# Another order for the statistics, norms and first key weights at the start of a transformer block on eight cores

**Profiler page.** One profiled execution on the slowest core, in us unless ns is written; L12 is line 12 of the kernel. 1 busy time (PEld: TensorE's weight loads), 2 busy tenths in 40 slices (PEclk: granted clock), 3 DMA queues, 4 the chain that ended last, 5 costly groups with the idle time before them and its releaser, 6 DMA issues.

```text
span 354.8 us, 5274 instructions; the slowest of 8 cores (353.7 to 354.8 us)
## 1 busy us (share of the span) xinstructions
PE 345.0 (97%) x1980; PEld 299.8 (85%) x1980; DVE 261.9 (74%) x562; ACT 159.0 (45%) x334; POOL 92.7 (26%) x80
## 2 busy tenths in 40 slices
PE   7899999999999999999999999999999999999993
PEld 6888889889888898889888898898888978978872
DVE  6865495989762677866879678767797578778983
ACT  2485572447262352663442636443626345333320
POOL 4362840244221042412240412242401201211001
PEclk9999999999999999999999999999999999999998
DMA  6997285221962021222130011330110300920001
GB/s 189 317 259 220 92 264 151 59 75 46 262 194 78 2 78 32 69 63 87 60 91 0 30 61 59 91 89 1 36 54 2 89 0 15 262 84 0 0 2 59
DMA packets 9097, 32.13 MB, mean 91 GB/s; under 512 B 1136, under 2 KB 1264, under 8 KB 8304
## 3 DMA queue, kind: packets, MB, share of 16 engines
q1 hardware_dynamic: 9072, 31.79, 30.6%
HBM read 31.26 MB, written 0.52 MB: 90 GB/s over the span
## 4 chain that ended last, share of the span: by engine, by line
PE 91%; DVE 3%; DMA 2%; ACT 1%; issue 1%; SPq 0%; POOLq 0%; POOL 0%; DVEq 0%
PE score L1115 12%; PE accum L1115 12%; PE score L1191 9%; PE accum L1141 9%; PE accum L1127 6%; PE tp L1257 4%; PE tp L1209 4%; PE score L1397 4%; PE accum L1300 3%; PE tp L1300 3%; DMA raw_v<-wv 2%; PE tp L1259 2%; PE accum L1230 2%; PE accum L1425 2%; PE accum L1169 2%; PE score L1230 2%
## 5 line engine op out<-in xcount | busy, mean ns | idle before, releaser
L608 POOL TENSOR_TENSOR w_kqo<-raw_kqo,w_kqo 128x512 fp32r<-128x512 f32 x16 | 20.8, 1297 | 143.7 <-ACT w_kqo L685 143.7
L745 ACT ACTIVATE probs<-score,small 128x512 f32<-128x512 f32 x48 | 32.8, 687 | 55.5 <-DVE small L944 39.4
L1115 PE MATMUL score<-tokens,w_kqo 128*128 128x512 f32 x192 | 47.5, 396 | 0.0
L1115 PE MATMUL accum<-tokens,w_kqo 128*128 128x512 f32 x192 | 46.3, 390 | 0.0
L1115 PEld LDWEIGHTS accum<-tokens,w_kqo 128*128 128x128 f32 x192 | 36.0, 188 | 7.6
L1115 PEld LDWEIGHTS score<-tokens,w_kqo 128*128 128x128 f32 x192 | 35.1, 188 | 6.9
L598 POOL TENSOR_TENSOR w_kqo<-raw_kqo,w_kqo 128x1024 fp32r<-128x1024 f32 x14 | 33.6, 2398 | 13.4 <-ACT w_kqo L681 13.4
L1191 PE MATMUL score<-keys,qt 128*128 128x512 f32 x144 | 36.5, 396 | 0.3 <-DVE qt L838 0.2
L1141 PE MATMUL accum<-w_v,tokens 128*128 128x512 f32 x144 | 33.5, 391 | 0.0
L1191 PEld LDWEIGHTS score<-keys,qt 128*128 128x128 f32 x144 | 26.2, 188 | 6.7 <-DVE qt L838 0.7
L1141 PEld LDWEIGHTS accum<-w_v,tokens 128*128 128x128 f32 x144 | 26.8, 188 | 5.5
(11 more groups left out here) (165 smaller groups left out, 750.3 us busy)
## 6 DMA issues: line engine op xcount, KB each, us to landing
raw_kqo<-wkqo SPq DMA_DIRECT2D x14, 512.0 KB, 4.3
ternary_f<-w SPq DMA_DIRECT2D x2, 2816.0 KB, 13.7
raw_kqo<-wkqo SPq DMA_DIRECT2D x18, 256.0 KB, 2.9
raw_v<-wv SPq DMA_DIRECT2D x7, 512.0 KB, 4.2
ternary_f<-x SPq DMA_DIRECT2D x8, 256.0 KB, 7.9
ternary_f<-w SPq DMA_DIRECT2D x1, 1536.0 KB, 11.7
tokens_f<-w SPq DMA_DIRECT2D x1, 1536.0 KB, 9.7
ternary_f<-w SPq DMA_DIRECT2D x1, 1280.0 KB, 8.9
```

Source lines behind the costliest of these rows:

```text
L608: nc.gpsimd.tensor_tensor(w_kqo[:, n % 2, 1, 2 * D:3 * D], raw_kqo[:, 2 * D:3 * D], f32(w_kqo[:, n % 2, 0, 2 * D:3 * D]), ALU.subtract).th ...
L745: nc.scalar.activation(probs[:, PLACES[n]:PLACES[n] + HALF], score[n][:, :], ACT.Exp, bias=negmax[:, t:t + 1], scale=1.0 if n == 1 else -1 ...
L1115: ins = nc.tensor.matmul(bank(op)[:, :], w_kqo[:, head % 2, a, c * E:(c + 1) * E], xnt[:, b, c, half_of(half)], start=(c == 0 and n == 0), ...
```

**Old kernel.**

- time, median of 3: 356.71 us (356.49 to 356.99)
- profiled execution: 356.66 us, its span 354.8 us (slowest core; the eight 353.7 to 354.8)
- TensorE busy: 345.0 us, 97%
- VectorE busy: 261.9 us, 74%
- ScalarE busy: 159.0 us, 45%
- GpSimd busy: 92.7 us, 26%
- chain that ended last: TensorE 91%, VectorE 3%, DMA 2%, ScalarE 1%
- GpSimd 128x512 subtraction (L608): mean 1297 ns
- granted TensorE clock, mean of a core: 0.995 to 0.998

**Computes.**

```python
def ref(x, W_Q, W_K, W_V, W_O):          # x 2x1024x512, 16 heads of 128, float32
    q, k, v = (einsum('bsd,hed->bhse', x, W) for W in (W_Q, W_K, W_V))
    scores = where(causal, -1e9, einsum('bhse,bhme->bhsm', q, k) / sqrt(128))
    z = einsum('bhsm,bhme->bhse', softmax(scores), v)
    return einsum('bhse,hde->bsd', z, W_O)
x = x + layernorm(attention(layernorm(x)))
x = x + layernorm(ternary_ffn(layernorm(x)))   # w1, w3, w2 cut to -s, 0, s; silu(h1) * h3
```

**Change tried.** The list of norms moves tile 7 from ScalarE to VectorE. VectorE takes the statistics of tiles 4, 5, 6 and 7 in a row, before `x_lo(3)`, then norms 6 and 7, then does `x_lo(4)` ahead of the first values' low part. The low part of the first key weights moves from VectorE to GpSimd, ahead of the 1/sqrt of tiles 4 and 5. ScalarE copies the first values' high part and rounds the query weights before it norms tiles 4 and 5. In the first values of tiles 1 to 3 the product with the weights' low part comes second and that with the tokens' low part third. TensorE transposes tile 7 behind the first of four chunks of the first keys.

```diff
--- before.py
+++ after.py
@@ -60,7 +60,7 @@
 EARLY = (("V", 0, 0), ("V", 0, 1), ("K", 0, 0), ("Q", 0, 0), ("K", 0, 1))
 
 
-VECTOR_NORMS, SCALAR_NORMS = (0, 1, 2, 3, 6), (4, 5, 7)
+VECTOR_NORMS, SCALAR_NORMS = (0, 1, 2, 3, 6, 7), (4, 5)
 
 VARIANCES = ((0, 1), (1, 1), (2, 1), (3, 1), (4, 2), (6, 2))
 
@@ -618,7 +618,14 @@
                 nc.gpsimd.tensor_tensor(w_v[:, pair % 2, 1, :], raw_v[:, :], f32(w_v[:, pair % 2, 0, :]), ALU.subtract
                                         ).then_inc(s_v, 1)
 
+            def first_k_lo():
+                pool.wait_ge(s_kq0_hi, 1)
+                nc.gpsimd.tensor_tensor(w_kqo[:, 0, 1, 0:D], raw_kqo[:, 0:D], f32(w_kqo[:, 0, 0, 0:D]), ALU.subtract
+                                        ).then_inc(s_k0, 1)
+
             for n, count in VARIANCES:
+                if n == 4:
+                    first_k_lo()
                 x_rstd_of(n, count)
                 for k in range(n, n + count):
                     if k in SCALAR_NORMS:
@@ -718,13 +725,11 @@
             first_v_hi(1)
             x_hi(3)
             first_kq_hi(0)
+            result_hi(("V", 0, 0))
+            first_kq_hi(1)
             x_norm(4)
             x_norm(5)
-            result_hi(("V", 0, 0))
-            x_norm(7)
-            x_hi(4)
-            first_kq_hi(1)
-            for n in range(5, KT):
+            for n in range(4, KT):
                 x_hi(n)
             kq_hi(1)
             result_hi(("V", 0, 1))
@@ -821,11 +826,6 @@
                 nc.vector.tensor_tensor(w_v[:, 0, 1, v_half(half)], raw_v[:, v_half(half)], f32(w_v[:, 0, 0, v_half(half)]),
                                         ALU.subtract).then_inc(s_v0[half], 1)
 
-            def first_k_lo():
-                dve.wait_ge(s_kq0_hi, 1)
-                nc.vector.tensor_tensor(w_kqo[:, 0, 1, 0:D], raw_kqo[:, 0:D], f32(w_kqo[:, 0, 0, 0:D]), ALU.subtract
-                                        ).then_inc(s_k0, 1)
-
             def x_lo(n):
                 dve.wait_ge(s_xhi, n + 1)
                 nc.vector.tensor_tensor(x_cols(1, n), xbank[n % XBANKS][:, :].rearrange("p (c q) -> p c q", c=C),
@@ -921,12 +921,13 @@
             first_v_lo(0)
             first_v_lo(1)
             x_statistics(4, 2)
+            x_statistics(6, 2)
             x_lo(3)
-            x_statistics(6, 2)
             early_norm(6)
+            early_norm(7)
+            x_lo(4)
             result_lo(("V", 0, 0))
-            first_k_lo()
-            for n in range(4, KT):
+            for n in range(5, KT):
                 x_lo(n)
             result_lo(("V", 0, 1))
             result_lo(("K", 0, 0))
@@ -1106,16 +1107,17 @@
 
                     pe.wait_ge(s_acc_free, done(RING[at - 2]))
 
-            def keys(op):
+            def keys(op, chunks=range(C)):
                 head, half = op[1], op[2]
-                if op in RING:
+                if op in RING and 0 in chunks:
                     take_turn(op)
-                for c in range(C):
+                for c in chunks:
                     for n, (a, b) in enumerate(TERMS):
                         ins = nc.tensor.matmul(bank(op)[:, :], w_kqo[:, head % 2, a, c * E:(c + 1) * E],
                                                xnt[:, b, c, half_of(half)], start=(c == 0 and n == 0),
                                                stop=(c == C - 1 and n == 2))
-                ins.then_inc(s_acc, 1)
+                if C - 1 in chunks:
+                    ins.then_inc(s_acc, 1)
 
             def queries(op):
                 head = op[1]
@@ -1158,7 +1160,7 @@
                 part, k = tile // 2, tile % 2
                 op = ("V", 0, part)
                 for n in parts:
-                    a, b = ((0, 0), (1, 0), (0, 1))[n]
+                    a, b = ((0, 0), (1, 0), (0, 1))[n] if tile == 0 else ((0, 0), (0, 1), (1, 0))[n]
                     pe.wait_ge((s_xhi, s_xlo)[a], tile + 1)
                     for c in range(C):
                         if tile == 0 and c % (C // 2) == 0:
@@ -1321,10 +1323,12 @@
             first_values(0, range(2, 3))
             for tile in range(1, HK):
                 first_values(tile)
-            for n in range(4, KT):
+            for n in range(4, 7):
                 x_transpose(n)
             pe.wait_ge(s_k0, 1)
-            keys(("K", 0, 0))
+            keys(("K", 0, 0), range(0, 1))
+            x_transpose(7)
+            keys(("K", 0, 0), range(1, C))
             pe.wait_ge(s_kq, 1)
             pe.wait_ge(s_xlo, KT)
             queries(("Q", 0, 0))
```

**After the run.** Change in run time: +0.29%.

| | before | after |
|---|---|---|
| time, median (range) | 356.82 us (356.49 to 357.25) | 357.72 us (357.64 to 358.75) |
| ratio after / before | | 1.0029, 95% interval 1.0018 to 1.0040 |
| profiled execution, span of the slowest core | 356.66, 354.8 us | 357.64, 355.8 us |
| TensorE busy | 345.0 us | 344.2 us |
| VectorE / ScalarE / GpSimd busy | 261.9 / 159.0 / 92.7 us | 263.5 / 158.4 / 93.4 us |

The change costs about 1.0 us (0.0029 x 356.8), and the spans of the slowest cores differ by the same 1.0 us.

A forecast was written before the change was run, and what follows sets the result against it. TensorE, 97% busy, was taken as the bound; low parts ending 0.5 us sooner and TensorE ready by 22.46 to 22.6 put the queries near 22.65, gaining about 0.5 us: 356.2 us, range 355.6 to 357.0.

The forecast's parts named there:

- TensorE bounds the kernel, and what its two holes lose, the end loses: TensorE, 97% busy: waits of 0.25 us for tile 7's norm and 0.43 us before the first queries delay the end.
- VectorE's low parts no longer wait for ScalarE: VectorE's x_lo chain: its gaps of 0.21 and 0.32 us behind ScalarE should close; five low parts 0.60 us apart.
- Two norms on VectorE, tiles 6 and 7, 0.46 us apart: VectorE, ahead of five low parts: two norms start 0.46 us apart; the last low part ends near 22.55, 0.5 us sooner.
- The norm of tile 6 starts 0.3 us later, behind GpSimd's added work: GpSimd's 1.30 us on key weights moves its variances from 15.12 to near 15.7, tile 6's norm from 18.23 to near 18.5.
- TensorE ready for the queries 0.25 us sooner: TensorE ahead of the queries: ready by 22.46 instead of 22.71, or 22.6 if tile 5 or 6 is normed late.
- The strongest way to slower: ScalarE's new order and GpSimd's delayed shifts bring tiles 4 to 6 1 us late to TensorE: 357.3 us; slower 0.15.
- Tile 7 transposed inside the keys: TensorE, first keys: the prediction counts no cost for transposing tile 7 there.

**Why the prediction was wrong.**

**The main cause.** The kernel got 1.0 us slower (357.72 against 356.82 us, ratio 1.0029) because VectorE's norm of token tile 6 met GpSimd's subtraction of the query weights (128x512, 1.27 us, begun 0.07 us sooner) and took 1481 ns instead of 545. TensorE waited 0.97 us for it. With GpSimd made to wait for the norms and nothing else changed, the norm took about 547 ns and the kernel 356.77 us, 1.0005 of before as measured again beside it (356.56 us); this gives back 0.0024 x 356.8 = 0.86 us. With only the key weights' low part moved back to VectorE both operations came a microsecond sooner, the norm still took 1493 ns, and the kernel 357.29 us. So the meeting, and not the hour, makes the norm long.

No run shows by what the norm is held. The Trainium skill, "SBUF — State Buffer", section "SBUF: two separate sides", says that VectorE and GpSimd share one pair of SBUF ports as an exclusive lock: a VectorE operation in a 2-port mode, or one with two SBUF inputs against a GpSimd operation that reads SBUF, and the GpSimd operation exclude each other for a whole instruction; whichever starts first has the ports, and the other waits. The trace agrees in the order: the norm started second and ended only behind GpSimd's subtraction. It does not agree, by these records, that the wait is whole: the subtraction had 1.20 us left to run when the norm started, and the norm lost 0.94 us. Whether the norm runs in a 2-port mode no row shows; it has one large SBUF input and takes 545 ns alone, where a VectorE subtraction of the same size takes 680. Low parts with one operand in PSUM (0.68 us) and the statistics of a tile pair (`bn_stats`, 1.25 us for two) ran beside a GpSimd subtraction at their usual length, which also agrees.

**TensorE bounds the kernel, and what its two holes lose, the end loses.** Right, and it carried the loss too: on core 0 the second half of the keys came 1.07 us later and the span ended 1.1 us later.

**VectorE's low parts no longer wait for ScalarE.** Right: the low parts of tiles 4 to 7 ran with no gap, 0.60 us apart. From the start of the norms to the end of the last low part the prediction counted 4.05 us; with GpSimd's subtraction held behind the norms it measured 4.00 us (18.50 to 22.50).

**Two norms on VectorE, tiles 6 and 7, 0.46 us apart.** This step failed: the first held the second back, which came 1.4 us behind it. The durations were taken from the old neighbourhood, where the norm of tile 6 had only a tiny GpSimd operation beside it. The change rounds the query weights on ScalarE at 16.01 us (about 20 us before) and takes tile 7's shift off GpSimd. GpSimd's next work, its large subtraction, therefore follows directly on the very operation (1/sqrt of tiles 6 and 7) that the norm waits for, and the two start together. This missed term, 0.94 us, is larger than the whole forecast gain.

**The norm of tile 6 starts 0.3 us later, behind GpSimd's added work.** The right mechanism, mis-sized: it started 0.85 us later. With the key weights' low part back on VectorE it started 0.2 us sooner than before the change, so that GpSimd work costs 1.05 us and not the 0.58 that the prediction counted (15.7 against 15.12). The 0.58 rested on core 3 of the trace before, where ScalarE had the key weights rounded 0.79 us ahead of GpSimd's first variance. On the other seven it was 0.29 to 0.31 us. Without the collision this term eats the gain: on core 0 the queries begin 0.02 us later than before and the second half of the keys 0.15 us later, where about 0.5 us sooner was forecast. The terms add up: 0.5 us forecast as gained, 0.55 lost by the later start and 0.94 by the collision give queries 0.99 us late, and 0.94 us was measured (10.66 against 9.72 us behind the start of the value matmuls).

**TensorE ready for the queries 0.25 us sooner.** This failed too. The hole ahead of tile 7 closed, but even with the collision taken away TensorE ended its last key weight load 0.42 us later than before (9.70 against 9.28 us). Two holes of 0.28 and 0.29 us, ahead of tiles 4 and 5, had taken the place of one of 0.19 us.

**The strongest way to slower.** The prediction gave slower a chance of 0.15 and named one way to it: tiles 4 to 6 come late behind GpSimd's shifts and ScalarE's new order, for a total of 357.3 us. Late shifts cost two holes, 0.26 and 0.28 us, at tiles 4 and 5. ScalarE's new order held nothing up: it had the query weights rounded at 16.6 and then waited 0.91 us for GpSimd. The largest hole was the collision, which neither the sum nor this way had, so it is by luck that its 357.3 us lies nearer the measured 357.72 than the forecast does.

**Tile 7 transposed inside the keys.** Given no cost, and by the trace it has none: with tile 7 ahead of the keys again the second half of the keys came 12.34 us behind the start of the value matmuls, on the same core as in the changed kernel (12.34). The changed order of terms in the first values and the place of the first values' low part were not tried alone.

**What to carry to other kernels.**

When work is moved to GpSimd or made ready sooner there, list what VectorE does in that window: a duration read from one neighbourhood does not hold in another. When one engine waits for an operation of another, and that other engine's next operation follows directly, the two start together every time: here they met on all eight cores. A wait that puts the less urgent one behind costs nothing if there is room: the held-back subtraction ended at 20.88, 1.7 us ahead of the queries. Where cores differ in the arrival of input, size a slack from several cores, not from the slowest.

**What the hardware showed that was not expected.**

The meeting cost VectorE 0.94 us, nearly three quarters of GpSimd's 1.27 us, though GpSimd was only 0.07 us ahead. The other side can lose as well. The kernel before already showed it: GpSimd's shift of tile 7, on 128x1 elements, began 0.06 us behind the norm and took 531 ns, where the two shifts that ran apart from a norm took 267 and 271:

```profile
L593 POOL TENSOR_SCALAR small<-small x3: 267/271/531, 16.2 to 18.2; 128x1 f32<-128x1 f32 x3
```

So the old neighbourhood was not free of the meeting; GpSimd came second there and paid 0.26 us. ScalarE waited 0.24 us for this shift before it normed tile 7, and the old hole in TensorE's loads (0.19 us) stood behind that norm. In the kernel with the key weights' low part on VectorE and GpSimd's subtraction behind the norms, this subtraction began while VectorE subtracted the key weights with both inputs in SBUF. GpSimd took 1.67 us instead of 1.29, VectorE its usual 0.69:

```profile
17.98 0.69 DVE L825 TENSOR_TENSOR w_kqo<-raw_kqo,w_kqo 128x512 fp32r<-128x512 f32 x1
```
```profile
18.15 1.67 POOL L603 TENSOR_TENSOR w_kqo<-raw_kqo,w_kqo 128x512 fp32r<-128x512 f32 x1 [1.12 <-DVE ternary_f L815]
```

In these three meetings the later operation lost, and each lost less than the time that the other still had to run: 0.94 of 1.20 us, 0.26 of 0.49 us and 0.38 of 0.52 us.
